# A softmax attention stage with one exponential per group of four heads, the maximum subtracted by GpSimd and the row sums taken from a column of ones

### Which function is being tuned?

```python
def _L1_attn_ref(x, Wq, bq, Wk, bk, Wv, bv, Wo, bo):
    ...
    q = split_heads(x @ Wq + bq)
    k = split_heads(x @ Wk + bk)
    v = split_heads(x @ Wv + bv)
    attn = jnp.einsum('bhqd,bhkd->bhqk', q, k) / jnp.sqrt(jnp.float32(HEAD_DIM))
    alibi = -slopes[:, None, None] * (Tx - 1 - jnp.arange(Tx, dtype=jnp.float32))[None, None, :]
    attn = attn + alibi
    causal = jnp.tril(jnp.ones((Tx, Tx), dtype=bool))[None, None]
    attn = jnp.where(causal, attn, jnp.finfo(jnp.float32).min)
    p = jax.nn.softmax(attn, axis=-1)
    out = jnp.einsum('bhqk,bhkd->bhqd', p, v).transpose(0, 2, 1, 3).reshape(Bx, Tx, C)
    return out @ Wo + bo
```

### Which lines change?

In the first layer nothing is changed. In the second layer the helpers shared with the first are replaced by loops of the stage's own. The scores have three banks, and the buffers of shifted scores and exponentials are three deep. GpSimd subtracts the maxima (adds their negatives) in place, one instruction per group; ScalarE then computes one exponential of the whole 112x448 group, without bias and accumulator. The exponentials are transposed undivided. Each head's values get a 17th column of ones, so that the value product also yields the row sum; ScalarE copies products and sums to `raw`, and VectorE divides once per token tile. Transposes of a group follow its scores by three groups, and its value products by four. The two spare products in each group go; six are run behind the last group. VectorE computes the masked queries before it places the keys, and places the values behind the first group's maxima.

```diff
+        TURN_LAG, PRODUCT_AT = 3, 4
...
-        v = sb("a1_v", [TP, TT, D])
+        v = sb("a1_v", [TP, TT, H, HD + 1])
+        raw = sb("a1_raw", [TP, TT, H, HD + 1])
+        inv = sb("a1_inv", [TP, TT, H])
+        lowest = sb("a1_lowest", [TP, 3, 4])
+        shift, expo = sb("a1_shift", [TP, 3, 4, TP]), sb("a1_expo", [TP, 3, 4, TP])
+        turned = sb("a1_turned", [TP, 2, 4, TP])
...
+        sc = [ps[0:TP, i, 0:4 * TP] for i in (0, 1, 6)]
+        pt, o = [ps[0:TP, i, 0:4 * TP] for i in (2, 3)], [ps[0:TP, i, 0:4 * (HD + 1)] for i in (4, 5)]
...
+                for g in range(GROUPS):
+                    pool.wait_ge(s["shifted"], g + 1)
+                    nc.gpsimd.tensor_tensor(shift[:, g % 3], shift[:, g % 3],
+                                            bcast(lowest[:, g % 3, :].unsqueeze(2), [TP, 4, TP]), ALU.add)\
+                        .then_inc(s["lowered"], 1)
...
                 keep_busy(nc, k, ps[:, 7, :], 22)
                 pe.wait_ge(s["q_heads"], C2)
                 pe.wait_ge(s["k_sb"], C2)
-                pe.wait_ge(s["v_sb"], 1)
-
-                def score_operands(p, h):
-                    return (q_heads[:, h // 8, h % 8, p * TP:(p + 1) * TP],
-                            k_T[:, h // 8, p * TP:(p + 1) * TP])
-
-                def value_product(out, p, h, j, probs):
-                    return nc.tensor.matmul(out[0:TP, j * HD:(j + 1) * HD], probs, v[:, p, h * HD:(h + 1) * HD],
-                                            start=True, stop=True)
-
-                attention_tensor(nc, pe, k, s, score_operands, value_product, sc, pt, o, ps[:, 7, :])
-                pe.wait_ge(s["o_sbuf"], GROUPS)
+
+                for g in range(GROUPS + PRODUCT_AT):
+                    if g < GROUPS:
+                        p = g // 4
+                        if g >= 3:
+                            pe.wait_ge(s["added"], g - 2)
+                        for j in range(4):
+                            h = 4 * (g % 4) + j
+                            last = nc.tensor.matmul(sc[g % 3][:, j * TP:(j + 1) * TP],
+                                                    q_heads[:, h // 8, h % 8, p * TP:(p + 1) * TP],
+                                                    k_T[:, h // 8, p * TP:(p + 1) * TP], start=True, stop=True)
+                        last.then_inc(s["scored"], 1)
+                    i = g - TURN_LAG
+                    if 0 <= i < GROUPS:
+                        pe.wait_ge(s["exp"], i + 1)
+                        if i >= 2:
+                            pe.wait_ge(s["turned_sb"], i - 1)
+                        for j in range(4):
+                            last = nc.tensor.transpose(pt[i % 2][:, j * TP:(j + 1) * TP], expo[:, i % 3, j, :],
+                                                       k.ident[0:TP, 0:TP])
+                        last.then_inc(s["turned"], 1)
+                    i = g - PRODUCT_AT
+                    if i == 0:
+                        pe.wait_ge(s["v_ones"], 1)
+                        pe.wait_ge(s["v_sb"], 1)
+                    if i >= 0:
+                        pe.wait_ge(s["turned_sb"], i + 1)
+                        if i >= 2:
+                            pe.wait_ge(s["raw"], i - 1)
+                        for j in range(4):
+                            last = nc.tensor.matmul(o[i % 2][:, j * (HD + 1):(j + 1) * (HD + 1)],
+                                                    turned[:, i % 2, j, :], v[:, i // 4, 4 * (i % 4) + j, :],
+                                                    start=True, stop=True)
+                        last.then_inc(s["product"], 1)
+                keep_busy(nc, k, ps[:, 2, :], 6)
+                pe.wait_ge(s["o_rows"], TT)
                 transpose_rows(nc, k, ps[:, 0:2, 0:TOKENS], o_rows).then_inc(s["oT"], 1)
                 keep_busy(nc, k, ps[:, 5, :], 4)
...
-                def place_output(g, bank):
-                    h = 4 * (g % 4)
-                    return nc.scalar.activation(o_rows[:, g // 4, h * HD:(h + 4) * HD], bank[0:TP, 0:4 * HD],
-                                                ACT.Copy)
-
-                attention_scalar(nc, act, k, s, pt, o, place_output)
+                for g in range(GROUPS + PRODUCT_AT):
+                    i = g - TURN_LAG
+                    if 0 <= i < GROUPS:
+                        act.wait_ge(s["turned"], i + 1)
+                        if i >= 2:
+                            act.wait_ge(s["product"], i - 1)
+                        nc.scalar.activation(turned[:, i % 2], pt[i % 2].rearrange("p (j t) -> p j t", j=4), ACT.Copy)\
+                            .then_inc(s["turned_sb"], 1)
+                    i = g - PRODUCT_AT
+                    if i >= 0:
+                        act.wait_ge(s["product"], i + 1)
+                        at = 4 * (i % 4)
+                        nc.scalar.activation(raw[:, i // 4, at:at + 4, :], o[i % 2].rearrange("p (j e) -> p j e", j=4),
+                                             ACT.Copy).then_inc(s["raw"], 1)
+                    if g < GROUPS:
+                        act.wait_ge(s["lowered"], g + 1)
+                        if g >= 3:
+                            act.wait_ge(s["turned"], g - 2)
+                        nc.scalar.activation(expo[:, g % 3], shift[:, g % 3], ACT.Exp).then_inc(s["exp"], 1)
...
+                nc.vector.memset(v[:, :, :, HD:HD + 1], 1.0).then_inc(s["v_ones"], 1)
                 nc.vector.tensor_tensor(k.res[:], k.x_tok[:], bcast(bo[:].unsqueeze(1), [TP, TT, D]), ALU.add)
-                dve.wait_ge(s["qk"], 2)
-                for c in range(C2):
-                    nc.vector.tensor_scalar(k_T[:, c, :], ps[:, 2 + c, 0:TOKENS], bqk[:, 1, c:c + 1], None,
-                                            ALU.add).then_inc(s["k_sb"], 1)
-                dve.wait_ge(s["v"], 1)
-                nc.vector.tensor_tensor(v[:], v_ps, bcast(bv[:].unsqueeze(1), [TP, TT, D]), ALU.add)\
-                    .then_inc(s["v_sb"], 1)
                 dve.wait_ge(s["q_sb"], C2)
                 dve.wait_ge(s["head_mask"], 1)
                 nc.vector.tensor_tensor(q_heads[:, 0], bcast(q_T[:, 0:1, :], [128, 8, TOKENS]),
                                         bcast(k.head_mask[:].unsqueeze(2), [128, 8, TOKENS]), ALU.mult)\
                     .then_inc(s["q_heads"], 1)
+                dve.wait_ge(s["qk"], 2)
+                for c in range(C2):
+                    nc.vector.tensor_scalar(k_T[:, c, :], ps[:, 2 + c, 0:TOKENS], bqk[:, 1, c:c + 1], None,
+                                            ALU.add).then_inc(s["k_sb"], 1)
                 dve.wait_ge(s["term"], 1)
 
-                def add_term(g, out, scores):
+                def finish_tile(p):
+                    dve.wait_ge(s["raw"], 4 * (p + 1))
+                    link(nc.vector.reciprocal(inv[:, p, :], raw[:, p, :, HD]))
+                    nc.vector.tensor_tensor(o_rows[:, p, :].rearrange("p (h e) -> p h e", e=HD), raw[:, p, :, 0:HD],
+                                            bcast(inv[:, p, :].unsqueeze(2), [TP, H, HD]), ALU.mult)\
+                        .then_inc(s["o_rows"], 1)
+
+                for g in range(GROUPS):
                     h = 4 * (g % 4)
-                    return nc.vector.scalar_tensor_tensor(
-                        out, scores[0:TP, 0:4 * TP].rearrange("p (j t) -> p j t", j=4), 1.0 / np.sqrt(HD),
-                        term[:, h:h + 4, :], ALU.mult, ALU.add)
-
-                attention_vector(nc, dve, k, s, add_term, sc)
+                    dve.wait_ge(s["scored"], g + 1)
+                    if g >= 3:
+                        dve.wait_ge(s["exp"], g - 2)
+                    nc.vector.scalar_tensor_tensor(
+                        shift[:, g % 3], sc[g % 3].rearrange("p (j t) -> p j t", j=4), 1.0 / np.sqrt(HD),
+                        term[:, h:h + 4, :], ALU.mult, ALU.add).then_inc(s["added"], 1)
+                    dve.wait_ge(s["added"], g + 1)
+                    nc.vector.tensor_reduce(lowest[:, g % 3, :], shift[:, g % 3], AX.X, ALU.max, negate=True)\
+                        .then_inc(s["shifted"], 1)
+                    if g == 0:
+                        dve.wait_ge(s["v"], 1)
+                        nc.vector.tensor_tensor(v[:, :, :, 0:HD], v_ps.rearrange("p t (h e) -> p t h e", e=HD),
+                                                bcast(bv[:].rearrange("p (h e) -> p h e", e=HD).unsqueeze(1),
+                                                      [TP, TT, H, HD]), ALU.add).then_inc(s["v_sb"], 1)
+                    if g % 4 == 3 and g > 8:
+                        finish_tile(g // 4 - 2)
+                for p in range(TT - 2, TT):
+                    finish_tile(p)
```

More of the change, by code:

```diff
@@ L1603, in layer1_attention @@
         o_T = sb("a1_oT", [128, C2, TOKENS])
-        attention_buffers(nc, ctx, k)
         ps = ctx.enter_context(nc.psum_tensor("a1_ps", [128, 8, 512], F32))
-        s = k.sems("a1", "qk q_sb k_sb v v_sb q_heads const mask head_mask term o_all oT oT_sb y link "
```

(6 more changed lines are left out.)

### Where does the old version spend its time?

The page is one execution under the profiler, slowest core; times in us unless marked ns, Lnnn a source line. Parts: engine busy times, 40 slices in busy tenths (PEclk is TensorE's granted clock), DMA queues, the critical chain, the costliest instruction groups (busy, mean ns, idle before and its releaser), DMA issues. The chain is left out here.

```text
span 1866.1 us, 42246 instructions
## 1 busy us (share of the span) xinstructions
PE 1747.8 (94%) x16477; PEld 900.9 (48%) x16477; DVE 1320.2 (71%) x2305; ACT 1131.5 (61%) x1689; POOL 969.3 (52%) x1021
## 2 busy tenths in 40 slices
PE   7989999989999999999999999999999888888898
PEld 3476788866666222222222222222333466666554
DVE  1362877787667999999999999999600364677622
ACT  2180566646633878878778887878877355565311
POOL 1010455539940888888788888888888110000000
PEclk9999999989999999999999999999999999899999
DMA  6002544457775011101110111100010262343000
GB/s 233 0 2 35 128 121 123 115 139 199 199 195 178 17 31 26 27 16 24 26 26 16 25 26 27 23 17 2 18 40 30 66 182 73 107 172 140 2 0 10
DMA packets 93732, 132.42 MB, mean 71 GB/s; under 512 B 9415, under 2 KB 83243, under 8 KB 93180
## 3 DMA queue, kind: packets, MB, share of 16 engines
q1 hardware_dynamic: 92684, 128.39, 25.4%
q10 hardware_dynamic: 864, 1.51, 0.3%
HBM read 89.78 MB, written 38.55 MB: 69 GB/s over the span
## 5 line engine op out<-in xcount | busy, mean ns | idle before, releaser
L1212 DVE TENSOR_REDUCE c_top<-c_ps 128x1 f32<-128x500 f32 x1344 | 815.5, 672 | 44.2 <-PE c_ps L938 37.9
L856 POOL TENSOR_SCALAR c_values<-c_values 125x896 f16<-125x896 f32 x768 | 721.5, 939 | 193.7 <-ACT c_values L1425 148.3
L1425 ACT ACTIVATE c_values<-c_ps 125x896 f32<-125x896 f32 x768 | 665.8, 917 | 173.4 <-PE c_ps L1028 158.9
L1040 PE MATMUL c_ps<-c_values,c_total 125*32 125x448 f32 x3072 | 369.9, 552 | 1.9 <-ACT c_values L1416 1.9
L938 PE MATMUL c_ps<-kx,c_qx 64*128 64x500 f16 x1152 | 285.2, 379 | 13.9 <-DVE c_top L1212 10.1
L1028 PE MATMUL c_ps<-c_qx,kx 64*125 64x448 f16 x1536 | 252.2, 366 | 0.0
L877 PE MATMUL c_ps<-shared_w,c_rows 128*125 128x256 f32 x768 | 183.1, 381 | 0.0
L1028 PEld LDWEIGHTS c_ps<-c_qx,kx 64*125 64x125 f16 x1536 | 105.3, 136 | 122.8 <-ACT c_values L1425 83.4
L877 PEld LDWEIGHTS c_ps<-shared_w,c_rows 128*125 128x125 f32 x768 | 144.9, 189 | 24.1 <-issue 0.2
L954 PE MATMUL c_ps<-kx,x_T 64*128 64x500 f16 x384 | 145.5, 379 | 3.3 <-DVE c_top L1212 3.2
L938 PEld LDWEIGHTS c_ps<-kx,c_qx 64*128 64x128 f16 x1152 | 71.8, 96 | 152.1 <-DVE c_top L1212 136.7
(11 more groups left out here) (282 smaller groups left out, 2167.2 us busy)
## 6 DMA issues: line engine op xcount, KB each, us to landing
c_rows<-in_ctx_T SPq DMA_DIRECT2D x96, 250.0 KB, 4.4
kx<-k_parts SPq DMA_DIRECT2D x192, 93.8 KB, 3.7
v<-c_halves SPq DMA_DIRECT2D x96, 132.8 KB
c_v<-v SPq DMA_DIRECT2D x16, 796.9 KB
k_parts<-c_parts SPq DMA_DIRECT2D x48, 250.0 KB, 2.6
k_T<-c_kback SPq DMA_DIRECT2D x48, 250.0 KB, 7.0
c_kT<-k_T SPq DMA_DIRECT2D x16, 750.0 KB
f_wgu<-in_f_Wgu SPq DMA_DIRECT2D x2, 1408.0 KB, 16.8
```

What stands on the lines that cost most here:

```text
L856: nc.gpsimd.tensor_scalar(probs[:, n % SLOTS], expo[:, n % SLOTS], ROUND_AT, 1.0, ALU.add, ALU.mult).then_inc(s["rounded"], 1)
L1040: last = nc.tensor.matmul(ps[32 * g:32 * g + 32, 3, 0:TOKENS], total[:], expo[:, n % SLOTS, g % 2, :], start=(at == 0), stop=False, skip_g ...
L1212: nc.vector.tensor_reduce(top[:, pair % 2, tile, at:at + 1], ring(n)[:, 0:BLOCK], AX.X, ALU.max)\
L1425: nc.scalar.activation(expo[:, n % SLOTS], ps[0:KP, 4 + 2 * (n % 2):6 + 2 * (n % 2), 0:TOKENS], ACT.Exp, scale=UNSCALE, bias=LN255).then_i ...
```

### What were the times without the change?

| what | value |
|---|---|
| median of 3 runs | 1870.62 us (1866.06 to 1872.87) |
| time of the profiled execution | 1867.82 us |
| span of the profiled execution | 1866.1 us |
| first scores to the transposes behind the last group | 1514.87 to 1563.02 us |
| start of the exponential of group 5 and of group 15 | 1528.95 and 1556.99 us |
| ScalarE idle before L230, 1514.8 to 1566 us | 16.0 us, behind the row maxima of L210 |
| VectorE in a group | 624 (scale and add), 620 (maxima), 169 (reciprocal), 625 ns (multiply) |
| ScalarE in a group | 4 x 376 (exponential), 523 (copy of the transposed), 208 ns (copy of the product) |
| granted TensorE clock, 1500 to 1580 us | 1.00 |
| granted TensorE clock, 1580 to 1620 us | 0.83 |

### What happened to the run time?

The kernel now needs 0.54% more time.

| what | before | after |
|---|---|---|
| median of 6 runs each | 1870.89 us | 1877.88 us |
| ratio, 95% interval | | 1.0054 (1.0029 to 1.0079) |
| time of the profiled execution | 1867.82 us | 1877.86 us |
| span of the profiled execution | 1866.1 us | 1876.1 us |
| first scores to the transposes behind the loop | 48.15 us | 59.10 us |

The kernel became slower, by 7 us. In the two profiles the stage itself is 11.1 us longer, and the spans differ by 10.0 us. What lies between these two numbers is code that the change does not touch: 4.6 us less ahead of the stage, 3.2 us more in the cross attention and 0.3 in the experts behind it.

The account below looks back on a forecast made before the run. TensorE was to bound the loop at 2.05 us a group: 12 us less in the loop, 0.4 from the head, 1 taken off for unseen waits, leaving 11.4 us less; 1859.2 us predicted, range 1854.5 to 1866.0.

Parts of the forecast that it names:

- TensorE's work in a group: In the new loop: scores, transposes and value products of one group, 2.00 us without a wait before, taken as 2.05.
- the strongest way to the other side: Without spare products TensorE pauses in the loop, its clock halves, kernel near 1880 us; slower by over 0.5% got 0.05.
- GpSimd's operation: In each group of the loop: GpSimd's one operation takes about 0.95 us, by its 1075 ns for 512 elements.
- The exponential of a group: On ScalarE in the loop: one exponential per group, about 0.55 us, estimated from a 0.52 us copy of the same size.
- The fill: Start of the loop: the values' bias (1.23 us) delays group 1; first value product ends about 7.7 us after first scores.
- The head: Ahead of the first scores: only 0.4 us gained, since 22 spare products hold TensorE from 1509.59 for 4.91 us.
- The loop as a whole: First scores to the transposes behind the loop: last scores at 29 us, about 7 more after, 36 against 48.15 before.
- What follows was to shift forward unchanged: Behind the loop: everything was to start earlier by the time gained, at unchanged length.

### Why was the prediction wrong?

**Main cause.** The change took two spare products per group out of TensorE's loop, and TensorE's granted clock fell from 1.00 to 0.50 at about 1520 us and stayed there until the loop ended. The loop went from 48.15 to 59.10 us. With 22 spare products put into the fill and the drain of the same new loop, and nothing else changed, the clock stayed 1.00 and the loop took 38.84 us. So the lost clock cost 20.3 us (59.10 less 38.84), and the new loop with its clock held was 9.3 us shorter than the old one (48.15 less 38.84). The kernel with those products took 0.9956 of the time before (0.9938 to 0.9975); the change as made took 1.0054 (1.0029 to 1.0079). The fall was no accident of one profile: the granted clock over the whole kernel was 0.962 to 0.973 in the six executions of the change as made, 0.979 to 0.984 in the ten with the 22 products, and 0.979 to 0.988 in 26 of the kernel before.

**The step that failed.** The prediction priced TensorE's work in a group at 2.05 us, from a stretch of the kernel before in which the clock was 1.00, and carried that clock over to a loop without spare products. It named the fall of the clock, near 1880 us, as the strongest way to the other side, and that came: 1877.88 us. But it gave slower only 5 in 100, and the range ended at 1866.0. It also laid such a fall to pauses in the loop; TensorE paused only in the fill and was then busy 10.00 us of every 10 at 0.50. The stretch was right as a measurement of the work and wrong as one of its speed: in the changed kernel a group took 3.73 us.

**What makes the clock fall, and what keeps it down.** These are two things. While the longer pipeline filled, TensorE paused for 0.70, 0.93 and 1.11 us, and the clock fell behind that. With spare products in the fill alone it kept 1.00 for the 23 us of the steady part, with no spare product there. With the pauses left and spare products only behind them, the clock fell between 1524 and 1525 us and was back at about 1528. And with a block of 20 in the middle of the loop, the same groups took 3.73 us ahead of it and 1.96 behind it. Once the clock was low, the loop's own work did not bring it back in 46 us, though TensorE was busy 10.00 us of every 10.

The length of a pause does not decide alone. With 12 spare products in the fill a pause of 1.11 us stayed, and the kernel before had one of 1.46, both at 1.00; in the drain of the loop that had spare products in its fill only, the clock fell behind a single pause of 0.58 us. No run removed the pauses without adding products, so it is not shown whether shorter pauses or the added products held the clock in the fill. The Trainium skill ("TensorE: Matmul & The Clock Gate", section "What's actually happening") says that the gate is set by how busy TensorE has recently been. The traces agree in that the fall came behind pauses, and disagree for the stretch after it, where full busy time stood beside a clock of 0.50.

**Was it the new structure?** No. The kernel before, with only its spare products in this loop left out, fell to 0.50 as well; its loop took 60.56 us and the kernel 1882.31 in one execution. At that clock old and new loops both take 3.73 us a group, so in the steady part all that the change took off ScalarE and VectorE bought nothing. With the two spare products kept in every iteration, the new loop took 41.99 us and the kernel 0.9968 of the time before (0.9948 to 0.9989).

**The terms of the sum.**
- TensorE's work in a group at full clock: 2.05 us forecast, 1.96 measured where the clock was 1.00 and no spare products ran; 3.73 at 0.50.
- GpSimd's operation: 0.95 forecast, 0.93 measured. The exponential of a group: 0.55 forecast, 0.58 measured.
- The fill: the first value product was to end 7.7 us after the first scores, and ended at 8.97 (1509.77 to 1518.74). The term left out is ScalarE's order: the transposes of the first group were done at about 1514.4, and ScalarE was idle then, but it copied them only at 1517.13, since the exponentials of groups 1 and 2 stand ahead of that copy in its program. TensorE waited 1.11 us for it.
- The head: 0.4 us forecast. From the start of the stage to the first scores the time went from 14.82 to 14.29 us, 0.5 less, as the block of 22 spare products set it.
- The loop as a whole, had the clock held: 36 us forecast, 38.84 measured, with 22 spare products in it that the forecast did not have. The last scores ended 30.2 us after the first began, in place of 29, and what follows them took 8.6 in place of 7.
- What follows was to shift forward unchanged. The transposes behind the loop still ran at the low clock (1.70 us against 0.99), and with what follows them the tail of the stage grew from 12.99 to 13.70 us.

**What stays open.** The cross attention behind the stage has clock dips of its own in every profile, and took between 197 and 205 us in the profiles, up to the experts' first routing product, untouched by any of these edits. It was longest, 204.6 us against 197.5 in the kernel before, behind the shortest stage, that with 22 spare products. Whether the shorter stage ahead of it makes a dip likelier was not tried. Of the six variants four have one execution each; the two with spare products in every iteration and with them in fill and drain have ten each. Why the clock falls in the drain behind one short pause is open too.

### What carries over to other kernels?

Products that look like waste may be paying for the clock of the products beside them: before removing them, price the stretch at both clocks, and give the lower one a real chance, above all where the same change makes the pipeline longer and so adds pauses at its fill. A rate read from a stretch is tied to the granted clock of that stretch. If fillers (products on spare data) are to go, take them out of the steady part and keep them where TensorE waits, at the fill and at the drain: that gave the shortest loop here, 38.84 us, against 41.99 with fillers everywhere and 59.10 with none. The times of the whole kernel do not tell the first two apart: 0.9956 (0.9938 to 0.9975) and 0.9968 (0.9948 to 0.9989) of the kernel before.

### What did the runs show of the hardware that was not expected?

The share of time in which TensorE is busy does not explain the clock: one loop ran 46 us at 0.50 with TensorE busy throughout, and the same loop ran 23 us at 1.00, busy throughout as well. Which it was depended on what stood ahead of it.

At the low clock it is not the streaming alone that slows. In the loop after, one weight load of the scores takes 307 ns between 1526 and 1560 us, against 178 in the same loop at 1.00 (with 22 spare products in fill and drain, 1526 to 1540 us), and one score product 407 against 271 ns.

GpSimd and VectorE slowed each other where the change laid them side by side. VectorE's masking of the queries (3.89 us) moved beside GpSimd's 16 small operations on the bias, and these went from 5.65 to 9.16 us. The line before, then the line after:

```profile
1501.80 5.65 POOL L1638 TENSOR_SCALAR a_term<-a_place 112x112 f32<-112x112 f32 x16
```

```profile
1497.25 9.16 POOL L1644 TENSOR_SCALAR a_term<-a_place 112x112 f32<-112x112 f32 x16
```

A division of a token tile took 1.10 us beside GpSimd's subtraction, and 0.42 with GpSimd idle, in the timeline of the kernel after:

```profile
1557.90 0.93 POOL L1655 TENSOR_TENSOR a_shift<-a_shift,a_lowest 112x448 f32<-112x448 f32 x1 [2.80 <-DVE a_lowest L1789]
1558.01 1.10 DVE L1776 TENSOR_TENSOR a_o<-a_raw,a_inv 112x256 f32<-112x256 f32 x1
...
1559.31 0.42 DVE L1776 TENSOR_TENSOR a_o<-a_raw,a_inv 112x256 f32<-112x256 f32 x1
```

The Trainium skill ("SBUF — State Buffer", section "SBUF: two separate sides") says that a pair of ports which VectorE and GpSimd share is held by one of them at a time, as an exclusive lock, also by a VectorE operation with two SBUF inputs, against a GpSimd operation that reads SBUF. Both numbers agree roughly with that: 3.5 us more for GpSimd beside 3.89 us of VectorE, and a division that ends 0.28 us after the subtraction does. Neither cost time here, since both engines had slack. The scaling and adding of the scores, read from PSUM, kept its 622 ns with GpSimd at work in the loop, and had 624 without.
